# First batch of a gated mixture: g0 loaded by GpSimd and turned by VectorE, shared Wi in eighths, shared down chunks first

## The diff under test

g0 is no longer loaded by the sync queue in front of Wo and turned by TensorE: GpSimd issues eight block loads once the first half of the expert's Wo has landed, and VectorE turns them with one 32x32 block transpose at the end of the first batch. The shared Wi0 and Wi1 are loaded and split in quarters each (eighths of both) instead of two quarters and a half each. In the first batch the down chunks run in the order shared 0, shared 1, expert 0, expert 1; the second shared chunk goes to the front bank in every batch. VectorE adds and turns the next h before it splits the expert's Wo, and splits it (hT_lo) before the expert half of the gate.

```diff
-        g0_sb = sb("g0_sb", [P, 2 * DC, D])
+        g0_blocks = sb("g0_blocks", [P, DC, 2 * D // BLK, BLK])
...
         def down_bank(net, c):
-            return down[0][:, c, :] if net == SHARED else (down[1], spare)[c][:, 0, :]
+            return ((down[0], front), (down[1], spare))[net][c][:, 0, :]
...
         def quarter(ap, q):
-            return ap[:, :, q * HALF // 2:(q + 1) * HALF // 2]
+            return ap[:, :, q % 2 * HALF // 2:(q % 2 + 1) * HALF // 2]
+        def quarters_before(kind, t):
+            return [(q, m) for q in (2, 3) for m in range(2)] if kind == "first" and t == 1 else []
...
             if kind == "first":
-                table = {1: [(0, 2), (0, 3)], 2: [(1, 0)], 3: [(1, 1)], 4: [(1, 2)], 5: [(1, 3)], 6: [(0, 4)],
-                         7: [(0, 5), (1, 4)]}
-                table[last] = table.get(last, []) + [(1, 5)]
+                table = {2: [(1, 0)], 3: [(1, 1)], 4: [(1, 2)], 5: [(1, 3)], 6: [(0, 4)],
+                         7: [(0, 5)]}
+                table[last] = table.get(last, []) + [(1, 4), (1, 5)]
...
         def load_first(eng, q, m):
             src = (sWi0, sWi1)[m]
-            eng.dma_start(quarter(raw_view(0, m), q),
+            eng.dma_start(quarter(raw_view(0, q // 2 * 2 + m), q),
...
             load_T0()
-            for q in range(2):
+            for q in range(4):
                 for m in range(2):
                     load_first(sp, q, m)
-            for k in WI_HALF1:
-                load_piece(0, k)
...
             load_x(1)
-            sp.dma_start(g0_sb[:, :, :], g0.rearrange("(c p) n -> p c n", p=P)).then_inc(g0_landed, 16)
...
+            pool.wait_ge(raw_landed[WO[0]], 16)
+            for q in range(Q):
+                for m in range(DC):
+                    col = m * P + q * BLK
+                    pool.dma_start(g0_blocks[q * BLK:(q + 1) * BLK, m],
+                                   g0[:, col:col + BLK].rearrange("(a r) k -> r a k", r=BLK)
+                                   ).then_inc(g0_landed, 16)
...
# ScalarE
                 for t in range(TILES):
+                    for q, m in quarters_before(kind, t):
+                        first_hi(q, m)
...
-                    if kind == "first" and t == H_TILE:
-                        for m in range(DC):
-                            act.wait_ge(g0T_ready, m + 1)
-                            nc.scalar.copy(g0T_sb[:, m, :], g0T[m][:, :, :].rearrange("p a d -> p (a d)")
-                                           ).then_inc(g0T_done, 1)
...
                 nc.scalar.copy(gate_half(gate_row, SHARED), down_bank(SHARED, 0)[0:1, :]).then_inc(row_done, 1)
+                if kind == "first":
+                    hT_hi(b + 1)
                 act.wait_ge(down_ready[0], b + 1)
                 nc.scalar.copy(gate_half(gate_row, EXPERT), down_bank(EXPERT, 0)[0:1, :]).then_inc(row_done, 1)
-                if kind != "last":
+                if kind == "middle":
                     hT_hi(b + 1)
...
# VectorE
+            def turn_g0():
+                dve.wait_ge(g0_landed, 16 * Q * DC)
+                nc.vector.transpose(
+                    g0T_sb[:, :, :].bitcast(INT32).rearrange("p m (a r) -> p (m a) r", r=BLK),
+                    g0_blocks[:, :, :, :].bitcast(INT32).rearrange("p m a k -> p (m a) k")).then_inc(g0T_done, 1)
...
                 if kind == "first":
-                    dve.wait_ge(g0T_done, DC)
+                    turn_g0()
+                    dve.wait_ge(g0T_done, 1)
                     dve.wait_ge(g1_landed, 16)
                 for i, net in enumerate((SHARED, EXPERT)):
+                    if kind == "first" and net == EXPERT:
+                        hT_lo(b + 1)
...
# TensorE
+                wait(pe, part_done, SC * b - SC)          # in h_product
...
-                    if kind == "first" and t == 0:
-                        pe.wait_ge(first_split[m], 1)
-                    elif kind == "first" and t == 1:
-                        pe.wait_ge(piece_split[m], 1)
-                    elif t % HALF_TILES == 0 and (net == EXPERT or kind == "first"):
-                        pe.wait_ge(piece_split[2 * (tt // HALF_TILES) + m], b + 2 if net == EXPERT else 1)
+                    if kind == "first" and net == SHARED:
+                        pe.wait_ge(quarter_split(t, m), 1)
+                    elif net == EXPERT and t % HALF_TILES == 0:
+                        pe.wait_ge(piece_split[2 * (tt // HALF_TILES) + m], b + 2)
...
-                    if t == H_TILE - 1 and kind == "first":
-                        turn_g0()
...
                 down_chunk(kind, 0, SHARED).then_inc(down_shared_ready, 1)
+                wait(pe, final_done[1], b)
+                if kind == "first":
+                    pe.wait_ge(h_done, 1)
+                    down_chunk(kind, 1, SHARED).then_inc(down_shared_ready, 1)
                 pe.wait_ge(prod_lo_done, TILES * (b + 1))
...
                 down_chunk(kind, 0, EXPERT).then_inc(down_ready[0], 1)
-                wait(pe, final_done[1], b)
-                pe.wait_ge(row_done, 2 * b + 1)
-                down_chunk(kind, 1, SHARED).then_inc(down_shared_ready, 1)
+                if kind != "first":
+                    if kind != "last":
+                        pe.wait_ge(h_done, b + 1)
+                    down_chunk(kind, 1, SHARED).then_inc(down_shared_ready, 1)
                 down_chunk(kind, 1, EXPERT).then_inc(down_ready[1], 1)
```

More of the change, by code:

```diff
@@ L119, in down_bank @@
         def down_bank(net, c):
-            return down[0][:, c, :] if net == SHARED else (down[1], spare)[c][:, 0, :]
-        turned0, hT0, h_rows0, g0T = (front, spare), down, (front, spare), down
+            return ((down[0], front), (down[1], spare))[net][c][:, 0, :]
+        turned0, hT0, h_rows0 = (front, spare), down, (front, spare)
         steps_landed, labels_landed = sem("steps_landed"), sem("labels_landed")
@@ L138, in conditioned_residual_kernel @@
         first_split = [sem(f"first{m}_split") for m in range(2)]
+        third_landed = [sem(f"third{m}_landed") for m in range(2)]
+        third_hi_done = [sem(f"third{m}_hi_done") for m in range(2)]
+        third_split = [sem(f"third{m}_split") for m in range(2)]
         tT_ready, x_hi_done, tT_hi_done = sem("tT_ready"), sem("x_hi_done"), sem("tT_hi_done")
@@ L148, in conditioned_residual_kernel @@
         down_ready = [sem(f"down{c}_ready") for c in range(SC)]
-        g0T_ready, g0T_done = sem("g0T_ready"), sem("g0T_done")
+        g0T_done = sem("g0T_done")
         half = {s: sem(f"half_{name}") for name, s in (
@@ L200, in quarter, with quarter_landed, quarter_hi_done, quarter_split @@
         def quarter(ap, q):
-            return ap[:, :, q * HALF // 2:(q + 1) * HALF // 2]
+            return ap[:, :, q % 2 * HALF // 2:(q % 2 + 1) * HALF // 2]
+        def quarter_landed(q, m):
+            return (first_landed[m], shared_landed[m], third_landed[m], shared_landed[m + 2])[q]
+        def quarter_hi_done(q, m):
+            return (first_hi_done[m], hi_done[m], third_hi_done[m], hi_done[m + 2])[q]
+        def quarter_split(q, m):
+            return (first_split[m], piece_split[m], third_split[m], piece_split[m + 2])[q]
+        def quarters_before(kind, t):
+            return [(q, m) for q in (2, 3) for m in range(2)] if kind == "first" and t == 1 else []
         def hT0_rows(kc):
@@ L250, in load_first @@
             src = (sWi0, sWi1)[m]
-            eng.dma_start(quarter(raw_view(0, m), q),
+            eng.dma_start(quarter(raw_view(0, q // 2 * 2 + m), q),
                           src[:, q * HALF // 2:(q + 1) * HALF // 2].rearrange("(c p) n -> p c n", p=P)
-                          ).then_inc((first_landed, shared_landed)[q][m], 16)
+                          ).then_inc(quarter_landed(q, m), 16)
         block = ctx.enter_context(nc.Block())
@@ L437, in piece_hi, with first_hi @@
                 nc.scalar.copy(piece_dst(is_shared(n), k, HI), raw_view(n, k)).then_inc(hi_done[k], 1)
+            def first_hi(q, m):
+                act.wait_ge(quarter_landed(q, m), 16)
+                k = q // 2 * 2 + m
+                nc.scalar.copy(quarter(piece_dst(True, k, HI), q), quarter(raw_view(0, k), q)
+                               ).then_inc(quarter_hi_done(q, m), 1)
             def prod_hi(b, t):
@@ L490, in _ @@
             act.wait_ge(gelu_warm_done, 1)
[L491 to L494, removed]
             x_hi(0)
@@ L554, in piece_lo, with first_lo @@
                                         f32(piece_dst(is_shared(n), k, HI)), ALU.subtract).then_inc(piece_split[k], 1)
+            def first_lo(q, m):
+                dve.wait_ge(quarter_hi_done(q, m), 1)
+                k = q // 2 * 2 + m
+                nc.vector.tensor_tensor(quarter(piece_dst(True, k, LO), q), quarter(raw_view(0, k), q),
+                                        f32(quarter(piece_dst(True, k, HI), q)), ALU.subtract
+                                        ).then_inc(quarter_split(q, m), 1)
```

(6 more changed lines are left out.)

## What the kernel has to compute

```python
h = x + T[itok_B_1_98 - 1] @ x
share  = (gelu(h @ sWi0) * (h @ sWi1)) @ sWo
expert = (gelu(h @ Wi0[e]) * (h @ Wi1[e])) @ Wo[e]        # e = itok_B_0_2[b]
gate_in = concat([expert[:, 0], share[:, 0]], axis=-1)    # 512 per batch, row 0 only
w = softmax(relu(gate_in @ g0) @ g1)                      # g0 is 512 x 256, g1 is 256 x 2
out = h + expert * w[0] + share * w[1]
```

## The kernel as it stood

| | us |
|---|---|
| time, median of 3 runs (lowest to highest) | 303.02 (302.92 to 303.25) |
| time of the profiled execution | 303.76 |
| its span | 301.9 |
| TensorE busy with matmuls | 297.4 (99%) |
| VectorE busy | 212.0 (70%) |
| ScalarE busy | 172.2 (57%) |
| GpSimd busy | 15.8 (5%) |
| granted clock of TensorE, mean | 1.0 of full speed |

### Its profile

One profiled execution on the slowest core, in us unless ns is written; L12 is line 12 of the kernel. 1 busy time (PEld: TensorE's weight loads), 2 busy tenths in 40 slices (PEclk: granted clock), 3 DMA queues, 4 the chain that ended last, 5 costly groups with the idle time before them and its releaser, 6 DMA issues.

```text
span 301.9 us, 6632 instructions
## 1 busy us (share of the span) xinstructions
PE 297.4 (99%) x2452; PEld 296.5 (98%) x2452; DVE 212.0 (70%) x398; ACT 172.2 (57%) x278; POOL 15.8 (5%) x30
## 2 busy tenths in 40 slices
PE   8999999999999999999999999999999999999996
PEld 8999999999999999999999999999999999999996
DVE  2599866886469855788476964688746985578635
ACT  4597735862377624774259743586336772476431
POOL 0000021000200001000010001100020000200010
PEclk9999999999999999999999999999999999999999
DMA  5999159751644325461534605254163441210001
GB/s 160 316 361 299 59 140 242 243 182 37 148 126 158 124 72 137 124 190 68 146 78 158 197 20 156 78 191 156 35 153 115 150 138 51 88 37 0 2 1 35
DMA packets 46879, 39.02 MB, mean 129 GB/s; under 512 B 15252, under 2 KB 38164, under 8 KB 46868
## 3 DMA queue, kind: packets, MB, share of 16 engines
q1 hardware_dynamic: 46452, 38.55, 42.6%
q10 hardware_dynamic: 416, 0.33, 0.4%
HBM read 34.93 MB, written 3.93 MB: 129 GB/s over the span
## 4 chain that ended last, share of the span: by engine, by line
PE 91%; DMA 3%; DVE 2%; ACT 2%; SPq 1%; issue 1%; DVEq 0%
PE up_gate L694 29%; PE up_lin L694 29%; PE down L704 22%; PE spare L704 8%; PE front L665 3%; DMA raw<-in_L_cond_sWi_dram 3%; DVE wo_split L553 1%; SPq L251 1%; DVE wi_split L553 0%; DMA steps_sb<-in_itok_B_dram 0%; ACT prod_split L442 0%; ACT wi_split L437 0%; SPq L273 0%; ACT g0T_sb L467 0%; ACT wo_split L437 0%
## 5 line engine op out<-in xcount | busy, mean ns | idle before, releaser
L694 PE MATMUL up_gate<-hT_split,wi_split 128*128 128x256 f32 x768 | 102.8, 283 | 0.4 <-DVE wi_split L553 0.4
L694 PE MATMUL up_lin<-hT_split,wi_split 128*128 128x256 f32 x768 | 102.6, 283 | 0.0
L694 PEld LDWEIGHTS up_gate<-hT_split,wi_split 128*128 128x128 f32 x768 | 96.7, 192 | 0.6 <-issue 0.6
L694 PEld LDWEIGHTS up_lin<-hT_split,wi_split 128*128 128x128 f32 x768 | 96.8, 192 | 0.0
L704 PE MATMUL down<-wo_split,prod_split 128*128 128x256 f32 x576 | 70.7, 283 | 0.2 <-DVE prod_split L560 0.2
L704 PEld LDWEIGHTS down<-wo_split,prod_split 128*128 128x128 f32 x576 | 69.7, 192 | 0.4 <-DVE prod_split L560 0.4
L573 DVE TENSOR_TENSOR prod<-up_lin,prod 128x512 f32<-128x512 f32 x64 | 44.1, 689 | 36.7 <-PE up_lin L694 28.1
L452 ACT ACTIVATE prod<-up_gate 128x512 f32<-128x512 f32 x64 | 38.3, 598 | 51.7 <-PE up_gate L694 45.2
L442 ACT CAST prod_split<-prod 128x512 fp32r<-128x512 f32 x64 | 39.3, 614 | 9.4 <-DVE prod L573 9.4
L560 DVE TENSOR_TENSOR prod_split<-prod,prod_split 128x512 fp32r<-128x512 f32 x64 | 43.7, 682 | 0.7
L553 DVE TENSOR_TENSOR wi_split<-raw,wi_split 128x1024 fp32r<-128x1024 f32 x34 | 41.3, 1214 | 2.4 <-ACT wi_split L437 2.3
(11 more groups left out here) (68 smaller groups left out, 134.3 us busy)
## 6 DMA issues: line engine op xcount, KB each, us to landing
raw<-in_L_cond_Wi_dram SPq DMA_DIRECT2D x32, 512.0 KB, 3.9
raw<-in_L_cond_Wo_dram SPq DMA_DIRECT2D x16, 512.0 KB, 4.2
out_dram<-out_sb SPq DMA_DIRECT2D x16, 128.0 KB, 1.8
x_sb<-in_x_dram SPq DMA_DIRECT2D x7, 256.0 KB, 2.8
h_spill<-h_blocks SPq DMA_DIRECT2D x28, 64.0 KB, 1.8
hT_blocks<-h_spill SPq DMA_DIRECT2D x7, 256.0 KB, 2.8
T_blocks<-in_L_cond_T_dram SPq DMA_DIRECT2D x48, 32.0 KB, 2.3
raw<-in_L_cond_sWi_dram SPq DMA_DIRECT2D x4, 256.0 KB, 3.7
```

Of the source, the lines that this page charges most:

```text
L694: last = nc.tensor.matmul(bank[:, j, :], wi_split[m][:, net, l, c, f * P:(f + 1) * P], hT_split[:, r, c, :], start=i == 0, stop=i == len(t ...
```

## A guess before measuring

TensorE was taken to bound the first batch and the whole span (busy 297.4 of 301.9 us). Savings of 0.88 + 0.59 + 0.40 = 1.87, less 0.1, gave 303.02 - 1.8 = 301.2 us, range 300.7 to 302.1.

## Timing with the edit

The kernel now needs 0.57% less time.

| | before | after |
|---|---|---|
| time, median of 6 runs each, side by side (us) | 303.25 (302.92 to 303.93) | 301.73 (301.34 to 302.23) |
| ratio, with its 95% interval | | 0.9943 (0.9928 to 0.9958) |
| time of the profiled execution | 303.76 | 301.54 |
| its span | 301.9 | 299.7 |
| TensorE busy | 297.4 | 295.5 |

The kernel became 1.3 to 2.2 us faster.

A forecast was written before the change was run, and what follows sets the result against it.

The forecast's parts named there:

- the later batches carry the lead to the end whole: After the first batch, work and order stay the same, so the lead of 1.87 us was expected to reach the end.
- new small waits: Waits such as the second tile's products behind four quarter splits on VectorE; 0.1 us was taken off the lead for them.
- 0.88 for the transposes of g0: In the first batch, the eight transposes of g0 leave TensorE, saving 0.88 us between their neighbours.
- 0.59 for the hole behind the second up tile: TensorE's wait for VectorE's split of the shared Wi's third piece goes with halved loads, saving 0.59 us.
- 0.40 for the wait ahead of the first expert down chunk: TensorE's 0.40 us wait for the last tile's products goes, covered by 2.88 us more work from shared, shared first.
- 1.87: Sum in us of the three savings on TensorE's path in the first batch: 0.88 + 0.59 + 0.40.
- g0 would land near 40 to 42: GpSimd's eight block loads of g0, from about 30 us, would land near 40 to 42, off the path.
- The row that stood in for them: Eight T_blocks loads of half the size took 7.76 us to issue, used to estimate g0's block loads.
- the estimate of 1.4: VectorE's turning of g0, 128x1024, was put at about 1.4 us by the doubled transpose of T.
- The other side: g0 5 us late, at 47, delays VectorE's split of h; TensorE waits about 3 us: 304.2 us; chance of slower 0.07.

## Review

### Why the prediction was right, and which term two parts share

The main cause of the measured outcome (0.9943 of the time before, about 1.7 us by that ratio) is that TensorE, which was busy 98.5% of the span, was rid of three idle or added stretches of its own stream in the first batch, and that no other engine took the gain back. From its first up tile to the start of the second batch it took 38.43 us before and 36.43 after (9.99 to 48.42, 9.81 to 46.24), 2.00 less: 0.65 behind the second up tile, 0.86 where g0 was turned, 0.49 in the down chunks. The last group of matmuls then started 2.19 earlier (293.92 against 296.11), which is those 2.00, 0.18 of an earlier first tile and rounding. So the step "the later batches carry the lead to the end whole" held, and of the new small waits for which 0.1 was taken off, none is named behind the start.

- **0.88 for the transposes of g0.** Right: the stretch across them fell by 0.86, of which 0.78 is the time from the first transpose to the next matmuls, and 0.07 a slower group behind them (1.51 for twelve matmuls instead of 1.44). With g0 moved alone the kernel took 302.22 against 303.59 (ratio 0.9963, interval 0.9950 to 0.9977).
- **0.59 for the hole behind the second up tile, removed by quarter loads.** Right in the profiled pair, 0.65 with the slower restart behind a wait. With the quarter loads alone the kernel took 303.04 against 303.59, 0.5 us less (ratio 0.9983, interval 0.9974 to 0.9992). The hole is not constant: in one of two further executions with the old loads it was absent, in the other 0.48, according to how long after the first tile's start the third piece landed. A hole read from one execution was summed as if it stood in all. That, with profiled executions of which the one before lay 0.51 above its median and the one after 0.19 below, fits the fact that the medians differ by 1.52 and not by 1.87 or 2.19; how much the hole costs on average was not measured by itself.
- **0.40 for the wait ahead of the first expert down chunk, credited to the new order of the down chunks.** The size was right (0.49 with what the matmuls behind it lost), the credit was not. The prediction reasoned that with both shared chunks first there are 2.88 more of TensorE work ahead of the expert chunk, more than the wait. But moving g0 alone, with the old order of everything, already took 0.28 of the 0.49 and the named wait with it, because two copies of g0T (0.97 us on ScalarE) vanished, which had held up the casts of Wo, VectorE's splits, the add of the next h, and so the last products. With only two such copies put back on ScalarE, and nothing put back on TensorE or the sync queue, the wait was there again (0.32) and the stretch 0.37 longer. On top of the moved g0 the two new orders are worth 0.20 in the trace (11.72 to 11.52), and in time less than the runs can tell (0.9952 without them, 0.9943 with them, intervals overlapping). What the new down order does without the moved g0 was not run. By the rows of before two chunks of 2.88 would have kept TensorE at work until 36.41 + 5.76 = 42.17, while the products were ready at 39.65, so by this estimate it would have covered the wait too: two parts of the change cover the same 0.40, and it counts once. The kernel before's own chain of waits listed the g0T copies between 31.96 and 32.93; the prediction read only its TensorE rows.
- **The new down order cannot be left out all the same.** VectorE's new order puts the split of the expert's Wo last, and with the old down order TensorE then waits 0.58 for it: 302.56 against 303.59, ratio 0.9974, and the stretch of the down chunks 0.80 longer. On top of the moved g0, one order pays for the other and together they nearly cancel.
- **g0 would land near 40 to 42.** Too late by more than 4: the issues began at 26.7, not 30, the eight took 5.34 us, and the last had landed by 35.9. The row that stood in for them, 7.76 us for eight smaller blocks, was of the sync queue while its other loads were under way. VectorE came for g0 at 39.25 and had the next h split by 42.02, 4.2 ahead of the second batch. The transpose on VectorE took 1.24 against the estimate of 1.4.
- **The other side: g0 late by 5, at 47, with the split of h and TensorE behind it, 304.2.** The mechanism was right. With the issue of g0 put off by 11.7 us the kernel took 310.74 (ratio 1.0232), but there the last block landed at 51.5 and not at 47, since the blocks were also slower to land (6.1 to 8.4 us for 3.0 to 4.5). TensorE stood still for 7.7 (46.63 to 54.34), and the restart cost a further 1.5, as the first matmuls ran at half the clock (12 in 2.73 instead of 1.44, then 12 in 1.65). In that trace TensorE started 2.80 behind the start of VectorE's transpose, so g0 at 47 would have meant 49.8 instead of 46.24, a wait of 3.6 by this estimate, near the 3 of the prediction. What the prediction did not have is that a later issue also lands more slowly, and that a long stop costs the clock.

For a load of 64 KB over 128 partitions issued from GpSimd, the Trainium skill, "DMA: Bandwidth & Descriptors", section "Bandwidth", gives 0.95 us of DMA time. Each block of g0 is 64 KB too, but over 32 partitions and in runs of 128 bytes, and its 3.0 to 4.5 us, 6.1 to 8.4 beside the loads of the second batch, are whole times from issue to landing under load, so no run here isolates that figure.

### What to carry to other kernels

When one engine is full and a part of the work is moved off it, look in the chain of waits at what else that work occupied: here 0.97 us of copies on a half-idle engine were what held the next wait. Changes made together should be credited one by one: here VectorE's new order with the old down order lost 0.8, and with the new down order the pair brought 0.20 in the trace and nothing that the times can tell. A load that lands 3.4 us before it is wanted, by a chain that itself ends 4.2 ahead of the next batch, can still be the worst risk in a change, if all it feeds stands ahead of a critical split on an engine that works in order, and if lateness makes it slower.

### What the runs showed of the hardware

With g0 issued 11.7 us later, one trace shows both levels of TensorE's clock around a stop that began at 46.63 (columns: stretch, busy time of PE, PEld, DVE, ACT, POOL, granted clock, DMA share, GB/s). From 46.70 to 49.00, with one last matmul, the granted clock was still 1.00, and from 47.50 to 51.00, with none, 0.96 on average. In the last 1.3 us of the stop it stands at 0.50 of full speed (1.2 of 2.4 GHz), it is still 0.50 over the first 2.4 us of matmuls back to back, and 1.00 from 58.7 on.

```profile
47.50:51.00 3.50, 0.00 (x0) 0.00 (x0) 0.00 (x0) 0.00 (x0) 0.00 (x0) 0.96 1.07 231
...
53.00:54.30 1.30, 0.00 (x0) 0.00 (x0) 1.30 (x6) 0.00 (x0) 0.00 (x0) 0.50 0.87 187
54.40:56.80 2.40, 2.40 (x11) 2.40 (x12) 1.66 (x10) 0.00 (x0) 0.41 (x1) 0.50 0.04 11
56.80:58.00 1.20, 1.20 (x9) 1.20 (x8) 0.80 (x4) 1.19 (x3) 0.00 (x0) 0.69 0.00 0
58.70:61.70 3.00, 3.00 (x27) 3.00 (x26) 3.00 (x5) 2.99 (x5) 0.00 (x0) 1.00 0.26 87
```

The Trainium skill, "TensorE: Matmul & The Clock Gate", section "What's actually happening", says that an idle array falls to 1.2 GHz and comes back to 2.4 GHz after a while of work; the trace agrees with its 0.50 and 1.00. The waits of 0.2 to 0.6 us in the other kernels left the clock at 1.00 in the profile, with the group of 12 behind the wait about 0.06 slower (1.50 instead of 1.44). That is not only the price of a wait: the group behind the four transposes of T, with no wait named, is as slow (1.51).

The same eight blocks of g0 landed in a median of 3.8 us when issued from 26.7 and 7.0 us when issued from 38.4, where the sync queue had its loads of Wi, Wo and T under way. The DMA engines' busy share was 0.83 from 26.7 to 31.4 and 0.36 from there to 36.0 in the first case, and 0.98 from 38.4 to 51.5 in the second. That the fuller engines made the blocks slower fits these shares, but no run takes the other loads away to show it. The issues on GpSimd took 0.65 each in both.
